# T[0] gathered in one piece of 8 KB rows instead of two chunks and a pair

### What is the reference?

```python
def reference(x, itok_B_1_98, L0_cond_T):      # x (32, 512, 512), tokens (32,), T (100, 512, 512), all f32 but the tokens
    Tb = T[fwd_steps - 1]                      # fwd_steps is itok_B_1_98
    return x + jnp.einsum('bij,bjk->bik', Tb, x)
```

### Which lines change?

T[0] is gathered by one indirect DMA with one 8 KB row for each partition, instead of two gathers of 2 KB rows (chunks 0 and 1) and one of 4 KB rows (chunks 2 and 3). Its index comes from the same small VectorE operation as those of T[2] and T[3]. The loads of x[0] chunks 2 and 3 are both issued once that gather has been, and the gathers that follow each come two places earlier in the order.

```diff
-            sp.dma_start(x_in[0][:, 2], x_by_chunk[2])._wait_ge(gathers_begun, T0_CHUNK1).then_inc(x_chunk_loaded[2], 16)
-            sp.dma_start(x_in[0][:, 3], x_by_chunk[3])._wait_ge(gathers_begun, T0_PAIR1).then_inc(x_chunk_loaded[3], 16)
+            sp.dma_start(x_in[0][:, 2], x_by_chunk[2])._wait_ge(gathers_begun, T0_WHOLE).then_inc(x_chunk_loaded[2], 16)
+            sp.dma_start(x_in[0][:, 3], x_by_chunk[3]).then_inc(x_chunk_loaded[3], 16)
...
-            pool.wait_ge(chunk_index_ready, 1)
-            for c in range(PAIR):
+            pool.wait_ge(partition_index_ready, 1)
+            pool.indirect_dma_start(
+                t_in[0][:].rearrange("p c n -> p (c n)"), None, table,
+                bass.IndirectOffsetOnAxis(ap=partition_index[:, 0:1], axis=0),
+                engine_sem=gathers_begun).then_inc(t_loaded[0], 16)
+            pool.wait_ge(pair_index_ready, 1)
+            for h in range(PAIRS):
                 pool.indirect_dma_start(
-                    t_in[0][:, c], None, table_by_chunk,
-                    bass.IndirectOffsetOnAxis(ap=chunk_index[:, c:c + 1], axis=0),
-                    engine_sem=gathers_begun).then_inc(t_chunk_loaded[c], 16)
-
-            pool.wait_ge(later_index_ready, 2)
-            for b, h in ((0, 1), (1, 0), (1, 1)):
-                pool.indirect_dma_start(
-                    t_in[b][:, h * PAIR:(h + 1) * PAIR].rearrange("p c n -> p (c n)"), None, table_by_pair,
-                    bass.IndirectOffsetOnAxis(ap=pair_index[:, b, h:h + 1], axis=0),
-                    engine_sem=gathers_begun).then_inc(t_pair_loaded[b][h], 16)
+                    t_in[1][:, h * PAIR:(h + 1) * PAIR].rearrange("p c n -> p (c n)"), None, table_by_pair,
+                    bass.IndirectOffsetOnAxis(ap=pair_index[:, h:h + 1], axis=0),
+                    engine_sem=gathers_begun).then_inc(t_pair_loaded[h], 16)
...
-            act.wait_ge(t_chunk_loaded[0], 16)
+            act.wait_ge(t_loaded[0], 16)
...
-                loaded = t_chunk_loaded[1] if c == 1 else t_pair_loaded[0][1]
-                nc.scalar.copy(t_high[0][:, c], t_in[0][:, c])._wait_ge(loaded, 16).then_inc(high_ready, 1)
+                nc.scalar.copy(t_high[0][:, c], t_in[0][:, c]).then_inc(high_ready, 1)
```

More of the change, by code:

```diff
@@ L35 @@
 EACH = PAIRS * (1 + PAIR)
-T0_CHUNK0, T0_CHUNK1, T0_PAIR1, T1_PAIR0, T1_PAIR1, T2_WHOLE = range(1, 7)
+T0_WHOLE, T1_PAIR0, T1_PAIR1, T2_WHOLE = range(1, 5)
 def x_done(b, c):
@@ L62, in build_program @@
     out = nc.dram_tensor("out", [BC, P, TILES, N], F32, kind="ExternalOutput").ap()
-    table_by_chunk = table.rearrange("r (c n) -> (r c) n", c=TILES)
     table_by_pair = table.rearrange("r (h n) -> (r h) n", h=PAIRS)
@@ L88, in build_program @@
         matrix = sb("matrix", [P, BC], F32)
[L89 to L94, removed]
+        pair_row = sb("pair_row", [P, PAIRS], I32)
+        partition_row = sb("partition_row", [P, BC], I32)
+        pair_index = sb("pair_index", [P, PAIRS], I32)
+        partition_index = sb("partition_index", [P, BC], I32)
         y_sum = [ctx.enter_context(nc.psum_tensor(f"y_sum{s}", [P, TILES, N], F32)) for s in range(CUTS)]
@@ L101, in build_program @@
         matrix_ready = sem("matrix_ready")
-        chunk_index_ready = sem("chunk_index_ready")
-        later_index_ready = sem("later_index_ready")
+        pair_index_ready = sem("pair_index_ready")
+        partition_index_ready = sem("partition_index_ready")
         zeros_ready = sem("zeros_ready")
@@ L109, in build_program @@
         x_loaded = {b: sem(f"x_loaded{b}") for b in range(2, BC)}
-        t_chunk_loaded = [sem(f"t_chunk_loaded{c}") for c in range(PAIR)]
-        t_pair_loaded = [[sem(f"t_pair_loaded{b}_{h}") for h in range(PAIRS)] for b in range(2)]
-        t_loaded = {b: sem(f"t_loaded{b}") for b in range(2, BC)}
+        t_pair_loaded = [sem(f"t_pair_loaded{h}") for h in range(PAIRS)]
+        t_loaded = {b: sem(f"t_loaded{b}") for b in (0, 2, 3)}
         high_ready = sem("high_ready")
@@ L152, in _ @@
         def _(pool):
-            nc.gpsimd.iota(chunk_row[:], [[1, PAIR]], base=0, channel_multiplier=TILES).then_inc(rows_ready, 1)
-            nc.gpsimd.iota(pair_row[:], [[0, PAIRS], [1, PAIRS]], base=0, channel_multiplier=PAIRS).then_inc(rows_ready, 1)
-            nc.gpsimd.iota(partition_row[:], [[0, BC - 2]], base=0, channel_multiplier=1).then_inc(rows_ready, 1)
-            pool.wait_ge(chunk_index_ready, 1)
-            for c in range(PAIR):
-                pool.indirect_dma_start(
-                    t_in[0][:, c], None, table_by_chunk,
-                    bass.IndirectOffsetOnAxis(ap=chunk_index[:, c:c + 1], axis=0),
-                    engine_sem=gathers_begun).then_inc(t_chunk_loaded[c], 16)
-            pool.wait_ge(later_index_ready, 2)
-            for b, h in ((0, 1), (1, 0), (1, 1)):
-                pool.indirect_dma_start(
-                    t_in[b][:, h * PAIR:(h + 1) * PAIR].rearrange("p c n -> p (c n)"), None, table_by_pair,
-                    bass.IndirectOffsetOnAxis(ap=pair_index[:, b, h:h + 1], axis=0),
-                    engine_sem=gathers_begun).then_inc(t_pair_loaded[b][h], 16)
+            nc.gpsimd.iota(partition_row[:], [[0, BC]], base=0, channel_multiplier=1).then_inc(rows_ready, 1)
+            nc.gpsimd.iota(pair_row[:], [[1, PAIRS]], base=0, channel_multiplier=PAIRS).then_inc(rows_ready, 1)
+            pool.wait_ge(partition_index_ready, 1)
[5 more added lines that the diff above has]
+            for h in range(PAIRS):
+                pool.indirect_dma_start(
+                    t_in[1][:, h * PAIR:(h + 1) * PAIR].rearrange("p c n -> p (c n)"), None, table_by_pair,
+                    bass.IndirectOffsetOnAxis(ap=pair_index[:, h:h + 1], axis=0),
+                    engine_sem=gathers_begun).then_inc(t_pair_loaded[h], 16)
             for b in range(2, BC):
@@ L173, in _ @@
                     t_in[b][:].rearrange("p c n -> p (c n)"), None, table,
-                    bass.IndirectOffsetOnAxis(ap=partition_index[:, b - 2:b - 1], axis=0),
+                    bass.IndirectOffsetOnAxis(ap=partition_index[:, b:b + 1], axis=0),
                     engine_sem=gathers_begun).then_inc(t_loaded[b], 16)
@@ L270, in _ @@
                     nc.scalar.copy(x_high[s][:, pair], x_in[b][:, pair])._wait_ge(loaded, 16).then_inc(high_ready, 1)
-                    loaded = t_pair_loaded[1][h] if b == 1 else t_loaded[b]
+                    loaded = t_pair_loaded[h] if b == 1 else t_loaded[b]
                     for k in range(h * PAIR, (h + 1) * PAIR):
@@ L294, in _ @@
             nc.vector.memset(zeros[:], 0.0).then_inc(zeros_ready, 1)
-            dve.wait_ge(rows_ready, 3)
+            dve.wait_ge(rows_ready, 2)
             nc.vector.tensor_scalar(bounded[:], token[:], float(1 - K), float(K), ALU.max,
@@ L302, in _ @@
                                            ALU.add)._wait_ge(token_bounded, 2).then_inc(matrix_ready, 1)
[L303 to L309, removed]
+            nc.vector.scalar_tensor_tensor(partition_index[:], matrix[:], float(P), partition_row[:], ALU.mult,
+                                           ALU.add)._wait_ge(matrix_ready, 1).then_inc(partition_index_ready, 1)
+            nc.vector.scalar_tensor_tensor(pair_index[:], matrix[:, 1:2].broadcast_to([P, PAIRS]),
+                                           float(P * PAIRS), pair_row[:], ALU.mult, ALU.add).then_inc(pair_index_ready, 1)
             for c in range(AHEAD):
```

### What does the profiler show before the change?

How to read it: one execution, slowest core, us unless ns; L and a number is a source line. 1 busy time by engine, 2 the same in 40 slices (tenths; PEclk the granted TensorE clock), 3 DMA queues, 4 the chain that set the end, 5 groups by cost and what they waited for, 6 DMA issues and landing times.

```text
span 60.5 us, 603 instructions; the slowest of 8 cores (58.3 to 60.5 us)
## 1 busy us (share of the span) xinstructions
PE 52.4 (87%) x214; PEld 38.9 (64%) x214; DVE 30.7 (51%) x51; ACT 18.7 (31%) x29; POOL 7.8 (13%) x14
## 2 busy tenths in 40 slices
PE   0999949999199978999999669999999999999920
PEld 0543308685188845888888348888887888889900
DVE  1034323070156049119990199999999952404220
ACT  0912440530460192085000899994000000000000
POOL 3007777770000000000000000000000000000000
PEclk9999999999999999999999999999999999999999
DMA  0393467968999799999999996000970029982622
GB/s 0 39 157 152 154 133 210 156 92 141 362 413 287 217 271 290 352 347 314 374 357 325 385 422 287 22 0 0 385 309 0 0 87 433 311 127 81 173 87 87
DMA packets 3330, 12.61 MB, mean 208 GB/s; under 512 B 512, under 2 KB 768, under 8 KB 2432
## 3 DMA queue, kind: packets, MB, share of 16 engines
q1 hardware_dynamic: 2304, 8.26, 42.2%
q0 software_dynamic: 880, 4.19, 26.6%
q10 hardware_dynamic: 144, 0.13, 0.6%
HBM read 8.39 MB, written 4.19 MB: 208 GB/s over the span
## 4 chain that ended last, share of the span: by engine, by line
DMA 40%; PE 36%; POOL 6%; issue 5%; DVE 4%; POOLq 2%; ACT 2%
DMA x_in<-x 35%; PE y_sum L210 6%; PE y_sum L241 6%; PE y_sum L237 6%; PE y_sum L240 6%; PE y_sum L215 6%; PE y_sum L209 6%; POOL t_in L167 4%; DMA token<-tokens 3%; POOLq L69 2%; POOL t_in L160 2%; DVE x_low L281 2%; ACT x_high L270 2%; DMA t_in<-table,partition_index 2%; DVE y_out L334 1%
## 5 line engine op out<-in xcount | busy, mean ns | idle before, releaser
L209 PE MATMUL y_sum<-x_high,t_high 128*128 128x512 f32 x44 | 17.6, 400 | 2.7 <-ACT t_high L261 1.4
L210 PE MATMUL y_sum<-x_low,t_high 128*128 128x512 f32 x44 | 17.4, 394 | 0.5 <-DVE x_low L281 0.5
L281 DVE TENSOR_TENSOR x_low<-x_in,x_high 128x1024 fp32r<-128x1024 f32 (+1 forms) x10 | 10.1, 1012 | 11.5 <-ACT x_high L270 8.2
L286 DVE TENSOR_TENSOR t_low<-t_in,t_high 128x512 fp32r<-128x512 f32 x15 | 9.8, 686 | 5.5 <-ACT t_high L261 5.5
L209 PEld LDWEIGHTS y_sum<-x_high,t_high 128*128 128x128 f32 x44 | 8.3, 188 | 5.9 <-ACT t_high L261 2.3
L291 DVE TENSOR_TENSOR y_out<-y_sum,x_in 128x512 f32<-128x512 f32 x15 | 9.5, 685 | 4.8 <-PE y_sum L241 4.8
L215 PE MATMUL y_sum<-x_high,t_low 128*128 128x512 f32 x44 | 11.8, 389 | 0.0
L210 PEld LDWEIGHTS y_sum<-x_low,t_high 128*128 128x128 f32 x44 | 8.3, 188 | 2.7 <-DVE x_low L281 1.1
L270 ACT CAST x_high<-x_in 128x1024 fp32r<-128x1024 f32 x6 | 6.3, 1048 | 11.0 <-DMA x_in<-x 11.0
L215 PEld LDWEIGHTS y_sum<-x_high,t_low 128*128 128x128 f32 x44 | 8.3, 188 | 1.7
L182 PE MATMUL y_sum<-zeros 128*128 128x512 f32 x10 | 6.7, 835 | 1.5 <-DVE zeros L294 1.5
(11 more groups left out here) (28 smaller groups left out, 16.8 us busy)
## 6 DMA issues: line engine op xcount, KB each, us to landing
out<-y_out SPq DMA_DIRECT2D x3, 1024.0 KB, 4.7
x_in<-x SPq DMA_DIRECT2D x2, 1024.0 KB, 22.3
x_in<-x SPq DMA_DIRECT2D x4, 256.0 KB, 4.4
x_in<-x SPq DMA_DIRECT2D x2, 512.0 KB, 13.0
out<-y_out SPq DMA_DIRECT2D x3, 256.0 KB, 3.3
out<-y_out SPq DMA_DIRECT2D x1, 128.0 KB, 2.2
out<-y_out ACTq DMA_DIRECT2D x1, 128.0 KB, 1.9
t_in<-table,pair_index POOLq DMA_INDIRECT x3, 10.7
```

The costliest lines, as they stand in the source:

```text
L209: first = nc.tensor.matmul(y_sum[s][:, m], high, x_high[s][:, c], start=(c == 0), stop=False)
L210: second = nc.tensor.matmul(y_sum[s][:, m], high, x_low[s][:, c], start=False, stop=False)
L281: nc.vector.tensor_tensor(x_low[b % CUTS][:, c:c + tiles], x_in[b][:, c:c + tiles], x_high[b % CUTS][:, c:c + tiles].bitcast(F32), ALU.sub ...
L286: nc.vector.tensor_tensor(t_low[b % CUTS][:, c], t_in[b][:, c], t_high[b % CUTS][:, c].bitcast(F32), ALU.subtract)._wait_ge(high_ready, t_ ...
```

### How long did it take before?

| what | before |
|---|---|
| median of 3 runs (lowest, highest) | 62.27 us (61.79, 68.64) |
| profiled execution: time, span of the slowest core | 62.33 us, 60.5 us |
| spans of the 8 cores | 58.3 to 60.5 us |
| TensorE matmul busy (share of span) | 52.4 us (87%) |
| VectorE, ScalarE busy | 30.7 us, 18.7 us |
| share of the chain that ended last: DMA, TensorE | 40%, 36% |
| x[0] chunks 0 and 1: first use on ScalarE | 4.24 us, 6.38 us |
| T[0] chunk 0, chunk 1, second pair: first use on ScalarE | 8.45 us, 11.33 us, 15.79 us |
| x[0] chunk 3: first use on ScalarE | 17.13 us |
| first gather of T[0]: issued by GpSimd | 4.41 us |

### What was expected?

Loads were taken to bound the opening and TensorE the rest: 62.3 us, minus 1.8 for product 2's earlier start, plus 1.0 for a possible fall in pace, gives 61.5 us, range 59.8 to 64.2.

### Faster or slower?

The kernel now needs 6.3% more time.

| | before | changed |
|---|---|---|
| first comparison: ratio, 95% interval | 1 | 1.063 [1.045, 1.082] |
| second comparison, later: ratio, 95% interval | 1 | 1.036 [1.026, 1.045] |
| profiled execution: time, span of the slowest core | 62.33 us, 60.5 us | 65.85 us, 63.2 us |
| mean granted TensorE clock, 8 cores | 0.994 to 1.000 | 0.943 to 0.972 |
| first real product begins, 8 cores | 8.84 to 10.59 us | 11.95 to 14.69 us |

In some executions of any of these programs the cores of one die run at a lower clock throughout; ratios leave those out, and also any execution more than 1.5% above the fastest of its kernel. The changed kernel's four executions took 65.2 to 66.0 us in the first comparison, its seven in the second 64.2 to 66.0 us.

What follows compares the result with a forecast made beforehand.

Steps and rivals of the forecast that it cites:

- T[0] lands at 11.7 us, the first product begins at 12.2: Opening loads: T[0]'s 1.05 MB all landed at 11.7 us; first product at 12.2, three microseconds later than before.
- larger rows bring the megabyte sooner: Gather of T[0]: 169 GB/s while small rows ran, against 373 later; larger rows would land it quicker than 11.6 us.
- Products 0 and 1 then run without a wait, and x[2] lands in time, so product 2 begins at 34.0 us: TensorE: 96 matmuls take 21.8 us from 12.2, so product 2 could begin 1.8 us before 35.82, with x[2] by 31.6.
- The saving of some 2 us in the loads ahead of x[2]: Loads: an estimated packet saving of some 2 us of transfer time would just let x[2] land at 31.6 us.
- Half odds on a fall of the clock, about 1 us in the sum: TensorE idle from 8.2 to 12.2 us: even odds on 4.4 us at half pace, costing 2.2 us, counted as about 1.
- TensorE's pace at the opening: Opening matmuls: weight loads every 0.86 us at 5.01 and 0.43 at 7.15, so half pace for some 4.4 us.
- The strongest way to the other side, 65.0 us: Early rate not due to small rows: T[0] at 14 us, pace falls, product 2 at 38.5; slower by over 2%: 0.25.

### Why was the prediction wrong?

The main cause of the measured outcome: the first product had to wait for one gather of the whole megabyte, TensorE stood idle for 3.8 to 7.1 us, and the granted clock fell to 0.5 (1.2 GHz) in that wait or up to 1.2 us behind it and stayed there through part of the first product, on all eight cores (on six of eight in a second profile). Shown by one edit: ten opening matmuls of zeros instead of five, which leave every load as it is and keep the clock at 1.0, brought the changed kernel from 1.036 [1.026, 1.045] of the kernel before to 1.003 [0.998, 1.008], both measured together on one chip. That explains why it got slower. That it got no faster either, even with the clock kept, is the second thing that the prediction had wrong.

The prediction was 61.5 us, a gain of 0.8; the changed kernel took 65.85 us in its profiled execution. Point by point:

- **T[0] lands at 11.7 us, the first product begins at 12.2.** This step failed, and by the most. T[0] landed at 11.4 to 14.1 us, on average at 12.8, and the first product of the slowest core began at 14.69, 2.5 us later than forecast. The estimate took the transfer rate of one core; the end is set by the core on which T[0] comes last. That larger rows bring the megabyte sooner was right: 12.8 us against 15.0 with small rows and the same wait.
- **Products 0 and 1 then run without a wait, and x[2] lands in time, so product 2 begins at 34.0 us, 1.8 sooner than before.** The matmuls and the missing waits were right: at full clock the 192 matmuls took 43.9 us, 0.229 us each, and no core waited behind its first product. But product 2 began at 38.32 us on the slowest core, and the gain of 1.8 us never came. The saving of some 2 us in the loads ahead of x[2] had no working behind it, and the average over the cores doesn't show it: x[2] was first used at 31.5 us before and at 31.3 now. On core 0 it came 3.1 us sooner, on core 2 it came 2.5 us later. A start of product 2 at 34.0 us needed x[2] by 31.6, and on four of the eight cores it came later (31.7 to 32.4 us). That no core waited for it fits TensorE's own late start: product 2 began at 35.4 to 38.3 us.
- **Half odds on a fall of the clock, about 1 us in the sum.** This step failed too, and it is the one that made the kernel slower than before. The clock fell on all eight cores. First to last matmul took 45.4 to 46.5 us instead of 43.9, that is 1.5 to 2.5 us more and 1.8 on the slowest core. TensorE's pace at the opening was read rightly from the trace (0.86 us between weight loads at 5.0 us, 0.43 at 7.15), and the idle time ahead was seen, but half of its price was averaged away. The Trainium skill, "TensorE: Matmul & The Clock Gate", section "What's actually happening", says of the clock that "the default state is throttled, and activity releases the throttle"; the trace agrees, with a clock of 0.50 from 14 to 17 us after TensorE had been idle since 7.6.
- **The strongest way to the other side, 65.0 us:** T[0] at 14 us, the fallen clock, and product 2 at 38.5. That is what came on the slowest core: 14.1 us, 0.50 and 38.32. It was given as the less likely outcome, with its two parts as separate chances, though a later T[0] also means a longer idle time for TensorE.

Of the 4.3 us between forecast and profiled time, 2.5 are the late first product and 0.8 the clock (1.8 instead of 1.0). Most of the rest, 0.8, lies outside the span.

The sum for the slowest core, from its timeline: first product 14.69 + 43.9 at full clock + 1.8 for the clock = 60.39 us for the last matmul's end. The kernel before ended it at 57.80, so 2.6 us were lost: 1.8 by the clock, and 0.8 by which the later start outweighs the waits that it removed. The profiled times differ by 3.5 us; 2.7 of it is in the spans, and the other 0.8 lies outside them and was not explained.

Why did the late start cost nearly nothing by itself? The kernel before started its first product at 9.0 us and then lost what it had won: it needed 48.8 us from its first to its last matmul on core 0, 4.9 more than at full clock without a wait. Its trace puts 3.1 us of that down to waits, 1.45 for T[0]'s second pair, 1.06 at the start of product 2 for x[2] and 0.63 in between; the rest was not traced to a cause. With the clock kept, the slowest core of the changed kernel begins at 13.55 and ends at 57.5. An early start on a quarter of the operand and a late start on all of it came out level, 1.003.

What stays open is why T[0] needs until about 12.8 us. With the later loads of x held it came at 12.3 us, with the later gathers held at 12.8; both together were not held. The size of the loss also differed between the two comparisons, 1.063 and 1.036 with intervals that just meet; in the second, T[0] came on average at 12.2 us instead of 12.8, and the ratio rests on the three fastest of seven executions.

### What carries over to other kernels?

A transfer that is merged for better bandwidth also merges its completion: the first consumer waits for the last byte. Count what the waiting engine's clock does in the meantime, and on the slowest core, not on the average one. The Trainium skill, "DMA: Bandwidth & Descriptors", section "Why a DMA increments its semaphore by 16 and not by 1", says that only the full count means that all data has landed; the runs agree as far as first use shows it: on one chip, one gather of the megabyte gave it at 11.2 to 13.3 us and the first of two halves at 8.9 to 10.6 us.

If the load must come whole, filler work sized to end just ahead of it holds the clock at no cost (1.003). With ten matmuls of zeros the clock held on every core whose idle time ahead of the first product was 1.5 us or less, and fell on the two where it was 2.6 us. Oversized, the filler becomes the wait itself (15 matmuls: 1.071). Splitting in two, so that the first half arrives sooner, does as well (1.001) without a size to tune. It only shortens the wait, though: in one profile of it a core still idled 4.0 us and its clock fell.

### What did the runs show of the hardware?

The length of the idle time did not by itself tell whether the clock fell. With ten opening matmuls, two cores of one run idled for 2.55 and 2.61 us ahead of the first product, had a clock of 0.50 from 15 to 18 us, and took 45.5 us from first to last matmul. In the repeated run of the changed kernel one core idled for 3.18 us, kept a clock of 1.00 until behind its last matmul, and took 43.94 us.

The granted clock's row doesn't show every slow stretch. In the kernel before it reads 1.00 from the start (core 0), while the weight loads of the opening zeros came 0.85 to 0.86 us apart until 5.87 us and 0.43 us apart from there.

The gather of 1.05 MB took 7.2 to 9.8 us (8.2 on average) from the start of its issue at 4.3 to 4.9 us to its first use. With the gathers behind it held it took 8.3 us on average, and with the loads of x behind it held 8.0.
